# In-degrees from the compacted edge columns, and source ranks from two running sums

**Profile.** The page is one execution under the profiler, slowest core; times in us unless marked ns, Lnnn a source line. Parts: engine busy times, 40 slices in busy tenths (PEclk is TensorE's granted clock), DMA queues, the critical chain, the costliest instruction groups (busy, mean ns, idle before and its releaser), DMA issues. The chain is left out here.

```text
span 3876.8 us, 86774 instructions
## 1 busy us (share of the span) xinstructions
PE 3431.1 (89%) x22519; PEld 2729.2 (70%) x22519; DVE 3120.5 (80%) x8022; ACT 2653.6 (68%) x7851; POOL 1978.2 (51%) x1642
## 2 busy tenths in 40 slices
PE   0599999979999972899999999995799999999999
PEld 0255555546666651788888888885699999999998
DVE  7899999966666633688888888885799999999996
ACT  0366666647777790677777777772588888888887
POOL 0333344404444304777777777772555555555552
PEclk6799999989999995999999999997899999999999
DMA  1244444436666681788888888883666666666663
GB/s 31 88 153 152 157 155 154 152 136 241 241 240 240 240 314 59 250 310 302 307 303 305 310 301 309 303 301 146 229 233 236 235 231 234 232 238 228 237 229 126
DMA packets 335122, 861.26 MB, mean 222 GB/s; under 512 B 98069, under 2 KB 152508, under 8 KB 322506
## 3 DMA queue, kind: packets, MB, share of 16 engines
q1 hardware_dynamic: 241082, 678.75, 48.9%
q10 hardware_dynamic: 28224, 102.77, 6.5%
q0 software_dynamic: 65744, 78.93, 6.5%
HBM read 521.95 MB, written 416.51 MB: 242 GB/s over the span
## 5 line engine op out<-in xcount | busy, mean ns | idle before, releaser
L2059 ACT ACTIVATE e_mine<-e_mine,e_attention 128x32 f32<-128x32 f32 x3136 | 684.8, 308 | 58.2 <-DVE e_attention L2197 57.8
L1608 PE MATMUL c_qkv_ps<-w_qkv_hi,c_ht_hi 128*128 128x256 f16 x2352 | 642.0, 273 | 23.9 <-DVE c_q L1629 23.4
L1608 PE MATMUL c_qkv_ps<-w_qkv_hi,c_ht_lo 128*128 128x256 f16 x2352 | 641.1, 273 | 0.0
L1608 PE MATMUL c_qkv_ps<-w_qkv_lo,c_ht_hi 128*128 128x256 f16 x2352 | 641.1, 273 | 0.0
L2014 POOL DMA_INDIRECT e_kv<-kv_table,e_near x392 | 420.5, 1073 | 128.1 <-issue 103.8
L714 POOL DMA_INDIRECT dst_slots<-dst_word,dst_goal x240 | 261.0, 1088 | 375.4 <-ACT a_hn L750 305.5
L1504 POOL DMA_INDIRECT c_got<-y_table,c_near x392 | 395.1, 1008 | 109.3 <-issue 97.1
L2006 POOL TENSOR_TENSOR e_kv<-e_kv,e_part_of 128x1024 f32<-128x1024 f32 x98 | 188.3, 1921 | 411.4 <-DVE e_part_of L2220 411.3
L2074 PE MATMUL e_out_ps<-w_out,e_mean_t 128*128 128x256 f32 x1568 | 392.8, 380 | 0.0
L788 PE MATMUL a_h_ps<-a_ht,w_t 128*128 128x512 f32 x784 | 359.4, 601 | 25.8 <-ACT h L732 25.8
L1005 PE MATMUL mix_ps<-w_mix,hb 128*128 128x256 f32 x1568 | 357.3, 381 | 26.7 <-ACT hb L974 26.7
(11 more groups left out here) (387 smaller groups left out, 8767.2 us busy)
## 6 DMA issues: line engine op xcount, KB each, us to landing
kv_table<-c_kv SPq DMA_DIRECT2D x98, 1024.0 KB, 8.4
h_table<-h ACTq DMA_DIRECT2D x98, 512.0 KB, 2.6
h<-h_table SPq DMA_DIRECT2D x98, 512.0 KB
y_table<-y_out ACTq DMA_DIRECT2D x98, 512.0 KB, 2.7
agg_table<-agg_out SPq DMA_DIRECT2D x98, 512.0 KB, 2.9
c_agg<-agg_table SPq DMA_DIRECT2D x98, 512.0 KB, 3.7
x_table<-c_x SPq DMA_DIRECT2D x98, 512.0 KB
q_table<-c_q SPq DMA_DIRECT2D x98, 512.0 KB, 6.0
```

Of the source, the lines that this page charges most:

```text
L1608: last = nc.tensor.matmul(into[:, j * D:(j + 1) * D], h[u][:, kc, j * P:(j + 1) * P], wt[:, kc, n * D:(n + 1) * D], start=m == 0, stop=m = ...
L2059: last = nc.scalar.activation(of_head, of_head, ACT.Copy, scale=attention[u][:, j, h, 0:1])
```

**Timings so far.**

| | before |
|---|---|
| median of three runs | 3878.02 us |
| the profiled execution's own time | 3878.51 us |
| its span in the trace | 3876.8 us |
| TensorE busy | 3431.1 us (89%) |
| VectorE busy | 3120.5 us (80%) |
| ScalarE busy | 2653.6 us (68%) |
| GpSimd busy | 1978.2 us (51%) |
| granted TensorE clock, mean | 0.958 |

**Reference program.**

```python
def gcn(x, edge_index, w1, b1, gamma, beta, w2, b2, w_gcn, b_gcn):
    n = x.shape[0]
    h = x @ w1.T + b1
    mean, var = jnp.mean(h, axis=0), jnp.var(h, axis=0)
    h = (h - mean) * jax.lax.rsqrt(var + BN_EPS) * gamma + beta
    h = jax.nn.relu(h) @ w2.T + b2
    xw = h @ w_gcn.T
    src = jnp.concatenate([edge_index[0], jnp.arange(n)])
    dst = jnp.concatenate([edge_index[1], jnp.arange(n)])
    deg = jax.ops.segment_sum(jnp.ones_like(dst, dtype=xw.dtype), dst, num_segments=n)
    dinv = jnp.where(deg > 0, jax.lax.rsqrt(jnp.maximum(deg, 1.0)), 0.0)
    norm = dinv[src] * dinv[dst]
    return jax.ops.segment_sum(xw[src] * norm[:, None], dst, num_segments=n) + b_gcn

def attention(x, row, col, Wq, bq, Wk, bk, Wv, bv, Wo, bo):
    q = (x @ Wq + bq).reshape(n, DH, H) * DH ** -0.5
    k, v = (x @ Wk + bk).reshape(n, DH, H), (x @ Wv + bv).reshape(n, DH, H)
    s = jnp.einsum('edh,edh->eh', q[row], k[col])
    m = jax.ops.segment_max(s, row, num_segments=n)
    e = jnp.exp(s - m[row])
    a = e / jax.ops.segment_sum(e, row, num_segments=n)[row]
    out = jax.ops.segment_sum(a[:, None, :] * v[col], row, num_segments=n)
    return out.reshape(n, -1) @ Wo + bo

x = x + gcn(relu(layernorm(x)), stack([src, dst]), ...)
x = x + attention(relu(layernorm(x)), src, dst, ...)
```

**Change tried.** The preparation no longer splits the destinations of all 588 columns. It counts the self edges with a running sum along each partition and a matmul over the partitions before it, and compares each self edge's position with its node: where there are as many self edges as nodes and each stands at its own number, every node has one, and the rule holds. The first stage then makes one histogram, from the 240 compacted columns, 3 beside one tile and 2 beside the next, one matmul each. Where the rule fails, a loop ahead of the first tile counts all 588 columns by themselves, one at a time; where it holds, that loop runs once and its result is multiplied by zero.

The sort keeps two running sums in PSUM, one for the even columns and one for the odd: `before_h` adds the edges of earlier partitions of a column ahead of its rank, `rest_h` the others of it behind its rank. Odd columns rank downwards from slot 127 of a subtile, even ones upwards from 0. The matmuls that copied a base in, those that summed a group of four columns into a total, and the VectorE copy of the total are gone; six operations on 8 columns replace three for the addresses.

```diff
-        v.tensor_scalar(work_i[:, 0, :], edges[:, 1, :], 2, P - 1, ALU.logical_shift_right, ALU.bitwise_and)
-        link(v.tensor_scalar(work_i[:, 1, :], edges[:, 1, :], 9, 2, ALU.logical_shift_right, ALU.logical_shift_left))
-        link(v.tensor_copy(dst_lo[:, :], work_i[:, 0, :]))
-        v.tensor_copy(dst_hi[:, :], work_i[:, 1, :])
+        dve.wait_ge(const_ready, 19)
         link(v.tensor_copy(edges_f[:, :, :], edges[:, :, :]))
-        link(v.tensor_scalar(work_i[:, 0, :], edges[:, 1, :], ROWS - 1, None, ALU.bitwise_and))
-        link(v.tensor_copy(member[:, :], work_i[:, 0, :]))
-        v.tensor_tensor(dst_hi[:, :], dst_hi[:, :], member[:, :], ALU.add)
-        link(v.tensor_tensor(self_lo[:, :], edges_f[:, 0, :], edges_f[:, 1, :], ALU.is_equal))
-        link(v.scalar_tensor_tensor(self_lo[:, :], dst_lo[:, :], 1.0, self_lo[:, :], ALU.add, ALU.mult))
-        v.tensor_copy(lo_pair[:, :, 0], dst_lo[:, :])
-        v.tensor_scalar(lo_pair[:, :, 1], self_lo[:, :], -1.0, None, ALU.add)
         link(v.tensor_tensor(apart[:, :], edges_f[:, 0, :], edges_f[:, 1, :], ALU.not_equal))
         v.reduce_sum(edge_count[:, :], apart[:, :], axis=AX.X).then_inc(counted, 1)
+        v.tensor_copy(node_of[:, :], edges_f[:, 1, :])
+        v.tensor_tensor(same[:, :], edges_f[:, 0, :], edges_f[:, 1, :], ALU.is_equal)
...
+        v.tensor_copy(dst_lane[:, :], df[:, 4, :])
+        v.scalar_tensor_tensor(same[:, :], node_of[:, :], float(plan.n), same[:, :], ALU.is_lt, ALU.mult)
+        v.tensor_scalar(dst_key[:, :], present[:, :], -1024.0, 1024.0, ALU.mult, ALU.add)
+        chain_dst(v.tensor_scalar(df[:, 4, :], df[:, 4, :], float(P), None, ALU.add))
+        v.tensor_tensor_scan(same_up[:, :], ones[:, :], same[:, :], 0.0, ALU.mult, ALU.add)
+        v.tensor_tensor(dst_key[:, :], dst_key[:, :], df[:, 3, :], ALU.add)
...
+        dve.wait_ge(same_summed, 1)
+        v.tensor_scalar(irregular[:, 0:1], same_ps[:, 1:2], float(plan.n), None, ALU.not_equal)
+        chain_dst(v.tensor_scalar(same_base[:, :], same_ps[:, 0:1], -1.0, None, ALU.add))
+        chain_dst(v.scalar_tensor_tensor(same_up[:, :], same_up[:, :], same_base[:, 0:1], node_of[:, :], ALU.add, ALU.not_equal))
+        v.tensor_scalar(irregular[:, 0:1], irregular[:, 0:1], unsorted[:, 0:1], None, ALU.max)
+        chain_dst(v.scalar_tensor_tensor(same_up[:, :], same_up[:, :], 1.0, same[:, :], ALU.mult, ALU.mult, accum_out=spread[:, 0:1]))
+        v.tensor_scalar(irregular[:, 1:2], spread[:, :], irregular[:, 0:1], None, ALU.max).then_inc(irregular_ready, 1)
...
+        v.tensor_scalar(uneven[:, :], same_ps[:, 2:3], 1.0, None, ALU.min)
...
+        v.tensor_scalar(uneven_cols[:, :], uneven[:, :], float(COLS - 1), None, ALU.mult)
...
+per_pair = -(-WIDTH // (NT // 2 - 1))
+per_tile = (per_pair + 1) // 2
+hot_hi = [sb(f"hot_hi{u}", [P, per_tile, NT * ROWS], F16, where=part) for u in two]
+hot_lo = [sb(f"hot_lo{u}", [P, per_tile, P], F16, where=part) for u in two]
...
+    def columns_of(i, u):
+        first = u * per_tile
+        count = per_tile if u == 0 else per_pair - per_tile
+        if isinstance(i, int):
+            count = max(0, min(count, WIDTH - i * per_pair - first))
+        return i * per_pair + first, count
...
-                for w in two:
-                    pe.wait_ge(hot_ready[w], tile + 1)
-                    for c in range(third):
-                        first = fixed and tile == 0 and w == 0 and c == 0
-                        end = fixed and tile == NT - 1 and w == 1 and c == third - 1
-                        for b in two:
-                            last = nc.tensor.matmul(hist_ps[b][:, :], hot_lo[w][:, c, b, :], hot_hi[w][:, c, :],
-                                                    start=first, stop=end)
-                    last.then_inc(hot_used[w], 1)
+                first, count = columns_of(i, u)
+                if count > 0:
+                    pe.wait_ge(hot_ready[u], i + 1)
+                    for c in range(count):
+                        last = nc.tensor.matmul(hist_ps[:, 0:NT * ROWS], hot_lo[u][:, c, :], hot_hi[u][:, c, :],
+                                                start=isinstance(first, int) and first + c == 0,
+                                                stop=isinstance(first, int) and first + c == WIDTH - 1)
+                    last.then_inc(hot_used[u], 1)
...
+        everyone = pe.value_load(uneven_cols[0:1, 0:1], min_val=0, max_val=COLS - 1) + 1
+        pe.wait_ge(zero_ready, 1)
+        nothing = zero[:, 0:P // 2].bitcast(F16)
+        for u in two:
+            nc.tensor.matmul(turn_ps[u][:, 0:NT * ROWS], nothing, lane[:, 0:NT * ROWS], start=True, stop=False)
+        pe.sem_inc(all_used, 1)
+        with pe.Fori(0, everyone) as n:
+            pe.wait_ge(all_ready, n + 1)
+            for u in two:
+                last = nc.tensor.matmul(turn_ps[u][:, 0:NT * ROWS], all_lo[:, u, :], all_hi[:, :], start=False, stop=False)
+            last.then_inc(all_used, 1)
+        for u in two:
+            last = nc.tensor.matmul(turn_ps[u][:, 0:NT * ROWS], nothing, lane[:, 0:NT * ROWS], start=False, stop=True)
+        last.then_inc(all_used, 1)
+        pe.wait_ge(all_taken, 2)
...
-        def one_hots(tile, w):
-            hold(dve, hot_used[w], tile)
-            for c in range(third):
-                col = bass.ds(tile * HIST + (w * third + c), 1)
-                v.tensor_scalar(hot_hi[w][:, c, :], lane[:, 0:NT * ROWS], dst_hi[:, col], None, ALU.is_equal)
-            last = v.tensor_tensor(hot_lo[w][:, :, :, :].rearrange("p c b q -> p (c b) q"),
-                                   lane[:, 0:P].unsqueeze(1).to_broadcast([P, 2 * third, P]),
-                                   lo_pair[:, bass.ds(tile * HIST + w * third, third), :].rearrange("p c b -> p (c b)")
-                                   .unsqueeze(2).to_broadcast([P, 2 * third, P]), ALU.is_equal)
-            last.then_inc(hot_ready[w], 1)
+        def one_hots(i, u):
+            first, count = columns_of(i, u)
+            if count == 0:
+                return
+            if not isinstance(i, int) or i > 0:
+                hold(dve, hot_used[u], i)
+            for c in range(count):
+                at = bass.ds(first + c, 1)
+                v.tensor_scalar(hot_hi[u][:, c, :], lane[:, 0:NT * ROWS], dst_key[:, at], None, ALU.is_equal)
+                last = v.tensor_scalar(hot_lo[u][:, c, :], lane[:, 0:P], dst_lane[:, at], None, ALU.is_equal)
+            last.then_inc(hot_ready[u], 1)
...
-                one_hots(tile, 0)
+                one_hots(i, u)
                 row_scales(v, dve, moments[u], std[u], rstd[u], shift[u],
                            std_ready[u], rstd_ready[u], shift_ready[u], i)
-            if at(0) is not None:
-                one_hots(tile, 1)
...
+        everyone = dve.value_load(uneven_cols[0:1, 0:1], min_val=0, max_val=COLS - 1) + 1
+        v.tensor_scalar(even[:, :], uneven[:, :], -1.0, 1.0, ALU.mult, ALU.add)
+        with dve.Fori(0, everyone) as n:
+            steps = 5
+            done = [0]
+            def link(ins):
+                done[0] += 1
+                ins.then_inc(degree_chain, 1)
+                dve.wait_ge(degree_chain, n * steps + done[0])
+            at = bass.ds(n, 1)
+            v.tensor_scalar(edge_i[:, 0:1], edges[:, 1, at], 2, P - 1, ALU.logical_shift_right, ALU.bitwise_and)
+            v.tensor_scalar(edge_i[:, 1:2], edges[:, 1, at], 7, 0x1FC, ALU.logical_shift_right, ALU.bitwise_and)
+            v.tensor_scalar(edge_i[:, 2:3], edges[:, 1, at], ROWS - 1, None, ALU.bitwise_and)
+            link(v.tensor_copy(edge_f[:, 2:4], edges[:, :, at].rearrange("p a o -> p (a o)")))
+            v.tensor_tensor(edge_self[:, :], edge_f[:, 2:3], edge_f[:, 3:4], ALU.is_equal)
+            link(v.tensor_tensor(edge_i[:, 1:2], edge_i[:, 1:2], edge_i[:, 2:3], ALU.bitwise_or))
+            link(v.tensor_copy(edge_f[:, 0:2], edge_i[:, 0:2]))
+            link(v.scalar_tensor_tensor(edge_self[:, :], edge_f[:, 0:1], 1.0, edge_self[:, :], ALU.add, ALU.mult))
+            link(v.tensor_scalar(edge_self[:, :], edge_self[:, :], -1.0, None, ALU.add))
+            assert done[0] == steps
+            hold(dve, all_used, n + 1)
+            v.tensor_scalar(all_hi[:, :], lane[:, 0:NT * ROWS], edge_f[:, 1:2], None, ALU.is_equal)
+            v.tensor_scalar(all_lo[:, 0, :], lane[:, 0:P], edge_f[:, 0:1], None, ALU.is_equal)
+            v.tensor_scalar(all_lo[:, 1, :], lane[:, 0:P], edge_self[:, 0:1], None, ALU.is_equal).then_inc(all_ready, 1)
+        hold(dve, all_used, everyone + 2)
+        v.tensor_scalar(all_degree[:, :], turn_ps[0][:, 0:NT * ROWS], uneven[:, 0:1], None, ALU.mult).then_inc(all_taken, 1)
+        v.tensor_scalar(n_self[:, :], turn_ps[1][:, 0:NT * ROWS], uneven[:, 0:1], even[:, 0:1], ALU.mult, ALU.add).then_inc(all_taken, 1)
...
-        v.tensor_scalar(dinv[:, :], hist_ps[0][:, :], 1.0, None, ALU.add)
-        v.tensor_copy(n_self[:, :], hist_ps[1][:, :])
```

(153 more changed lines are left out.)

18 lines of the change are left out of this document (4 added, 14 removed).

**Forecast.** It took TensorE and VectorE as full in the first stage and TensorE as setting the second's pace. First stage -108, second -94, leftover take -4, added checks and loop +6 sum to -200 us: 3678 us, range 3610 to 3745.

**Effect.** Run time went down by 6.6%.

The change takes 3623.9 us (median; 3623.01 to 3625.3), against 3879.22 us for the kernel before in the same comparison: a ratio of 0.934 with a 95% interval from 0.9329 to 0.935, 255 us less. The profiled execution took 3622.85 us, with a span of 3621.1 us and a mean granted clock of 0.952.

A forecast was written before the change was run, and what follows sets the result against it.

The forecast's parts named there:

- The two stages that it named: First stage: 6.8 to 5.7 us a tile, 108 us less; second stage: 6.5 to 5.3 us, 94 us less.
- Both engines are full: First stage before the change: TensorE busy 192.2 and VectorE 192.8 of 200 us, both taken to set the pace.
- The term that was mis-sized in the first stage: First stage's new time a tile, put at 5.7 us against 6.8: 1.1 us less on 98 tiles, 108 us.
- an allowance for three engines that hand to each other through one product buffer: First stage: hand-overs among TensorE (4.8 to 5.2 us), VectorE (4.4) and ScalarE (4.5 plus wait) raise the tile to 5.7 us.
- ScalarE 4.5 plus its wait: First stage after the change: ScalarE needs 4.5 us a tile plus its wait for the scale and shift.
- the matmuls of a sorted column: Second stage: 5.75 matmuls a column become 3, 1.3 us off 6.5 a tile; 5.3 us taken on 78 tiles, 94 us less.
- Checks and the loop for irregular edges: Before the first tile: checks in the preparation and one loop pass, minus a dozen wide operations, add 6 us together.
- The last round of 16 columns: The take left over after the last tile of the second stage gains some 4 us.
- The slower way out: Self edges break the rule: 588 rounds of some 2 us give near 4850 us; chance of slower 0.05.

**Why the prediction was right, and where it was wrong.**

It forecast 3678 us (3610 to 3745) and faster; 3623.9 us lies in the range, 54 us below the forecast and 14 us above the range's lower end. The two stages that it named gave the gain, in the order that it gave, but both gains were larger: -108 and -94 us were forecast, -146 and -111 us were measured, of 255 us in all.

**The main cause.** In the first stage VectorE set the old pace of 6.8 us a tile with its one-hot rows for the histograms. Leaving out half of the histogram's matmuls on the kernel before changed nothing (ratio 0.9999), while halving the narrow one-hots alone took 44 us off. But that relief ends early: TensorE with all its matmuls needs 6.25 us a tile, as two runs showed with it busy for 200.00 of 200 us: the old kernel with the narrow one-hots halved, and the changed kernel with the old number of histogram matmuls put back (3721.1 us). The change cut both loads, from 588 columns with two matmuls each to 240 with one, and only that let the stage come down to 5.23 us. VectorE's relief by itself is worth about 0.55 us of the 1.6 us a tile; the rest needed the matmuls gone as well.

**"Both engines are full" was half wrong.** TensorE was busy for 192.2 of 200 us and VectorE for 192.8, and the prediction took both for limits. TensorE was none: with half of its histogram matmuls gone its busy time fell to 166.58 us and the pace stayed. Its 192.2 us held some waiting besides: 29.5 tiles at its floor of 6.25 us are 184 us of work, by estimate. The ends of matmuls are modelled in this profile, so a short wait can count as busy. The Trainium skill says in Perfetto Trace Analysis, section Identifying the Most-Contended Engine, that matmul busy share is not a good measure of how close a kernel is to roofline, because pipelined instructions look smaller in the trace. This trace agrees that the share misleads, but here it read too high, 192.2 us for some 184. For VectorE the busy share told the truth here: 192.8 of 200 us, and less work on it alone made the kernel faster.

**The term that was mis-sized in the first stage was the new pace.** The prediction put TensorE at 4.8 to 5.2 us, added an allowance for three engines that hand to each other through one product buffer, and came to 5.7 us; the mean over the 98 tiles is 527.4/98 = 5.38, and 5.23 in the steady part. TensorE's real work is near 6.25 - 9.5 x 0.165 = 4.7 us a tile, an estimate from the run with the old number of matmuls. It does not set the new pace: with three more matmuls a tile the kernel took only 6.7 us longer, 0.07 us a tile, so those matmuls filled waiting time. VectorE's work does not set it alone either: with 1.4 us more of one-hot work a tile on the changed kernel (3699.6 us) the tile grew by 0.83 us, to 6.06. The prediction named "ScalarE 4.5 plus its wait" beside TensorE and then stacked the allowance on TensorE's figure: 0.3 to 0.5 us a tile too many, 38 us in all. ScalarE is busy for 4.5 us of the new tile and waits 0.44 us for VectorE and 0.28 us for TensorE. Whether its work or the hand-overs around it hold the new pace stays open, as no run took work off ScalarE.

**In the second stage a term was missing.** The prediction counted the matmuls of a sorted column, 5.75 down to 3, and put the removed copy of the running total at nothing. In the kernel before, VectorE stood in front of that copy until TensorE had finished the total, and the pick of a rank, for which TensorE's next column waited, was queued behind the copy (start and length in us, in brackets the idle time before it):

```profile
968.15 0.57 DVE L1113 TENSOR_SCALAR sort_base<-sort_total 128x392 f16<-128x392 f32 x1 [3.79 <-PE sort_total L1024]
968.64 0.56 DVE L1120 SCALAR_TENSOR_TENSOR sort_chosen<-sort_prefix,sort_hot 128x392 f32<-128x392 f32 x1
...
969.44 0.34 PE L1017 MATMUL sort_prefix<-sort_base,ident_h 128*128 128x392 f16 x1 [1.16 <-DVE sort_chosen L1120]
```

TensorE's waits for the pick between the first and the last scaled tile (total us, times, longest) in the kernel before, after the change, and with the old number of matmuls put back on the changed kernel (3693.7 us):

```profile
PE sort_prefix L1017 <- DVE sort_chosen L1120: 36.1, 27, 6.3
...
PE sort_prefix L1109 <- DVE sort_chosen L1202: 21.3, 26, 5.7
...
PE sort_prefix L1109 <- DVE sort_chosen L1205: 5.7, 1, 5.7
```

So TensorE lost some 2.75 x 208 x 0.165 = 94 us of matmuls and 36.1 - 21.3 = 14.8 us of waits, together near the 111 us of the stage. Putting the matmuls back returned only 70 us, since part of them filled the waits that were left, 21.3 down to 5.7 us. Of the 41 us that did not come back, 36.1 - 5.7 = 30.4 us are waits for the pick that the kernel before had and that run did not; the rest is not shown. That these waits came from the copy is read from the order of the operations: the copy was not put back alone.

**The small terms held.** Checks and the loop for irregular edges were put at 6 us and cost 3.2 us until the first tile. The last round of 16 columns was to gain 4 us and gained 2.0: its ranks came sooner, but GpSimd wrote 24 columns of words one after another, as it had before, and set the end. The slower way out, self edges that break the rule, did not arise: the loop ran once, with two matmuls at 141.2 and 141.5 us.

**What to carry to other kernels.**

Two engines that are both over 95% busy need not both be limits: take a part of each load away by itself, and where one returns time (here VectorE, 44 us) and the other nothing (here TensorE, with a ratio of 0.9999), the engine that returned nothing was only waiting along. Then put each old load back on the new kernel to read the floor that it would give: the floors were 6.25 and above 6.06 us where the old pace was 6.8 and the new one 5.23, which tells how much of the gain needed both cuts. In a loop that runs through several engines, the busy time and the waits of each engine add up to the pace, so such a sum names no limit; a small load added to one engine shows whether it has room (here three matmuls a tile for 0.07 us).

**What the runs showed of the hardware.**

A float16 matmul of 392 columns with weights of its own starts every 0.165 us at a granted clock of 1.00 (the higher of the two levels, 2.4 GHz), while its row says 329 ns; work worked out from the mean of a group would be twice too much. The comparison of 768 float16 elements with both operands broadcast took 947 ns and that of 384 took 549 ns, about 1.04 ns an element, while the comparison of 392 with one number for each partition took 337 ns in all. One of GpSimd's indirect writes in the last round lasted 7.20 us before and 6.89 us after the change, where its neighbours took 0.97 us, and moved the end by about 6 us, the excess over a neighbour; why was not tried. The rows of the kernel after:

```profile
1214.63 6.89 POOL L1311 DMA_INDIRECT src_slots<-staged_word,staged_goal  x1 [0.30 <-issue]
...
1222.70 0.98 POOL L1311 DMA_INDIRECT src_slots<-staged_word,staged_goal  x1 [0.85 <-POOL staged_word L1306]
```
